# GpSimd's scatter of routed rows moved behind its norm of the batch before, in the attention pipeline of layer 1

## The chip, the cores and the metric

The kernel runs on one core of a Trainium2 chip. The metric is the device time of one execution, in microseconds. A NeuronCore has five engines with an instruction queue each: TensorE (PE), VectorE (DVE), ScalarE (ACT), GpSimd (POOL) and SyncE (SP, which here only issues DMAs). They meet through semaphores.

## The reference

A model of two layers over x of 8 batches x 512 tokens x 128 features, in float32. Each layer has an attention block and a feed-forward block, both behind a layer norm that is modulated by vectors of the batch:

```
h = _layernorm(x) * (1 + ca) + sa
x = x + ga * _L1_attn_ref(h, ...)
h = _layernorm(x) * (1 + cb) + sb
x = x + gb * _L1_ffn_ref(h, ...)      # top 2 of 8 experts for each token
```

Layer 1's attention has a local part (windows of 64 tokens, 16 heads of 8 features), a global part (128 keys: a convolution's output and a fixed memory), a gate that mixes the two, and an output projection. Its feed-forward sends each token to 2 of 8 experts.

## The kernel before

Every engine's program is written out by hand, with explicit semaphores. Each layer has two stages: a pipeline over the 8 batches that does the attention, the second norm and the routing, and then a loop over blocks of 128 routed rows that does the experts. Between them stands a DRAM array `slots`: each token's normed row goes twice into it, to the place that the router gave it, by GpSimd's indirect DMAs (the scatter; 8 DMAs of 128 rows a batch).

The change is in layer 1's pipeline. `attention_rows(step)` runs `step(i)` for i = -2 to 9, and each engine has its own `step`. Within a step the engines work on different batches: f = i + 2 (first norm), a = i + 1 (keys, global scores), i (attention), b = i - 1 (output projection, residual, second norm), c = i - 2 (modulation, routing, scatter). The order of the calls in a `step` is the order in the engine's queue.

The parts that touch the change:
- VectorE, `residual(b)` (L952, then L491 and L495): adds the projection to X and takes the statistics `mv`.
- GpSimd, `ln_scale` and `normalise(b)` (L1039, L1041, L1048): waits for `mv`, makes `veps`, `rstd` and the normed `xh`.
- VectorE, `modulate(c)` (L959, L961), second call of its next step: writes `h2`, the first half of the payload `pay`, from `xh`.
- VectorE, `router` and `place` (to L569): write weights and destinations into `pay` and `slot`. ScalarE's `second_copy` (L1193) makes the payload's second half.
- GpSimd, `scatter(1, c, k)` (L1059): 4 indirect DMAs for each k, from `pay` by `slot`. `scattered(1, c)` waits until all 8 have landed and adds one to `pay_free`.
- VectorE, behind `modulate` in its step: `max_local(i, 0)` (L914), `global_keys`, `add_front`, `max_local(i, 1)`.
- TensorE, in its step: `score_local(i, 0)` (L1831), `attend_global(i, 0)` (L1904, L1906), `h2_T(c)` (L1496), `again_global(i, 1)` (L1867).
- GpSimd, at the start of its next step: `local_keys` (L1139, L1141), `gated_out` (L1146), `difference` (L1152).

The lines that carry the order:

```
# VectorE, modulate(b)
v.wait_ge(S["c_xh2"], 4 * b + 4)
v.wait_ge(S["pay_free"], NB + b + 1)
# TensorE, h2_T(b), then again_global(i, 1) through bank_free with k = 1
t_.wait_ge(S["c_h2"], 2 * b + 2)
t_.wait_ge(S["c_mx"], b * UNITS + (HG - 1 + k) * NHG + g + 1)
# GpSimd, before its loops; then in scattered(l, b)
p.sem_inc(S["pay_free"], 1)
p.wait_ge(S["scattered"], (b + l * NB) * SCAT + SCAT)
```

SyncE stores X and loads the next X and `mrow` behind `c_h2`.

Of the kernel before, what the change touches and what calls it, by code (L numbers as in the profile page):

```python
# [58 lines left out]
def build(nc, io):  # L59
    nc.disable_value_cache = True  # L60
    with ExitStack() as ctx:
# [227 lines left out]
        def ok(b):  # L289

            return 0 <= b < NB
# [37 lines left out]
        def settled(eng):  # L329

            eng.sem_inc(S["settled"], 1)
# [700 lines left out]
        def _(p):  # L1032
            G_ = nc.gpsimd

            def ln_scale(s_stats, s_rs, b, veps=veps, mv=mv, rstd=rstd):

                p.wait_ge(S[s_stats], 8 * b + 8)
                settled(p)
                G_.tensor_scalar(veps[:, :], mv[:, :, 1], LN_EPS, None, ALU.add).then_inc(S[s_rs], 1)  # L1039
                p.wait_ge(S[s_rs], 2 * b + 1)  # L1040
                G_.tensor_tensor(rstd[:, :], veps[:, :], nhalf[:, :], ALU.pow).then_inc(S[s_rs], 1)  # L1041
                p.wait_ge(S[s_rs], 2 * b + 2)

            def normalise(s_xh, b, xh=xh, x=x, mv=mv, rstd=rstd):
                for t in range(NT):
                    if t == 0:
                        settled(p)
                    G_.tensor_scalar(xh[:, t, :], x[:, t, :], mv[:, t, 0:1], rstd[:, t:t + 1], ALU.subtract,  # L1048
                                     ALU.mult).then_inc(S[s_xh], 1)
            def scatter(l, b, k):  # L1050

                if k == 0:
                    p.wait_ge(S["a_h2" if l == 0 else "c_h2"], 2 * b + 2)
                    p.wait_ge(S["q_f"], (b + l * NB) * Q_STEPS + Q_STEPS)
                else:
                    p.wait_ge(S["copied"], b + l * NB + 1)
                settled(p)
                for t in range(NT):
                    p.indirect_dma_start(io["slots"], bass.IndirectOffsetOnAxis(ap=slot[:, k, t:t + 1], axis=0),  # L1059
                                         pay[:, k, t, :], None).then_inc(S["scattered"], 16)  # L1060

            def scattered(l, b):

                p.wait_ge(S["scattered"], (b + l * NB) * SCAT + SCAT)
                p.sem_inc(S["pay_free"], 1)
# [36 lines left out]
            def step(i, p_, units, prev, nxt, prev2):  # L1102
                a, b, c, q = i + 1, i - 1, i - 2, 1 - p_
                for j in range(DH):
                    if nxt and j == 0:
                        norm_first(a)
                    if units:
                        received(i, j, not prev)
                    if prev and j == 1:

                        p.wait_ge(S["load_b0"], 32 * b + 32)
                        G_.tensor_tensor(owg[:, :], wa0[:, W_O, :], mrow[:, M_GA, :], ALU.mult).then_inc(S["a_owg"], 1)
                    if prev2 and j == 1:
                        scatter(0, c, 0)
                    if prev2 and j == 2:
                        scatter(0, c, 1)
                    if prev and j == 3:
                        p.wait_ge(S["a_y1"], b + 1)
                        G_.tensor_tensor(y1, y1, gss[q], ALU.mult).then_inc(S["a_y"], 1)
                    if prev2 and j == 4:  # L1120
                        scattered(0, c)
                    if prev and j == 5:
                        ln_scale("ln2_st", "ln2_rs", b)
                        normalise("a_xh2", b)
                    if nxt and j == 6:
                        decay(a, q)
                    if prev and j == 7:
                        ln_scale("a_st3", "a_rs3", b)
            recurrent_rows(p, front, step)
            results(0)  # L1130

            def norm_front(b):
                ln_scale("ln1_st", "ln1_rs", b + NB, vepsf, mvf, rstdf)
                normalise("c_xh1", b, xhf, xf, mvf, rstdf)

            def local_keys(b, q):

                p.wait_ge(S["c_xT"], b + 1)
                G_.tensor_tensor(xmk[q][:, 0, :], xTs[q], mask4[:, 0:1].to_broadcast([P, T]), ALU.mult).then_inc(S["c_xm"], 1)  # L1139
                for r in range(1, HG):  # L1140
                    G_.tensor_scalar(xmk[q][:, r, :], xTs[q], mask4[:, r:r + 1], None, ALU.mult).then_inc(S["c_xm"], 1)  # L1141

            def gated_out(b):

                p.wait_ge(S["load_k"], 32 * b + 32)
                G_.tensor_tensor(owg[:, :], wo1[:, :], mrow[:, M_GA, :], ALU.mult).then_inc(S["c_owg"], 1)  # L1146
                G_.tensor_tensor(obg[:, :], outb[:, :], mrow[0:1, M_GA, :], ALU.mult).then_inc(S["c_owg"], 1)

            def difference(b, q):
                p.wait_ge(S["c_nev"], b * 4 + 4)  # L1150
                p.wait_ge(S["c_ng"], b + 1)
                G_.tensor_tensor(dT, lgT[q][:, 1, :], lgT[q][:, 0, :], ALU.subtract).then_inc(S["c_dl"], 1)  # L1152

            def step(i):
                a, b, c, f = i + 1, i - 1, i - 2, i + 2
                if ok(a):
                    local_keys(a, a % 2)
                if ok(b):
                    gated_out(b)
                    difference(b, b % 2)  # L1160
                if ok(f):
                    norm_front(f)
                if ok(c):
                    scatter(1, c, 0)
                    scatter(1, c, 1)
                if ok(b):
                    ln_scale("ln2_st", "ln2_rs", b + NB)
                    normalise("c_xh2", b)
                if ok(c):
                    scattered(1, c)  # L1170
            p.wait_ge(S["prep_v"], MASKS)
            attention_rows(step)
            results(1)

# [925 lines left out]
```

## Time and profile before

| | us |
|---|---|
| median of 3 runs | 1555.27 (1548.62 to 1555.5) |
| the profiled execution | 1554.8 |
| its span | 1553.0 |
| mean granted clock | 0.869 of full |

### The profile page before, as it was taken

The numbers are of one execution on the slowest core, as the hardware profiler recorded it, in microseconds if no ns is written. First come the engines' busy times: TensorE is split into PE (matmuls) and PEld (weight loads), VectorE is DVE, ScalarE is ACT, GpSimd is POOL, SyncE is SP. The second block draws the span as 40 slices with busy tenths as digits, with TensorE's granted clock in tenths as the row PEclk, the third lists the DMA queues.
The fourth block names the chain that finished last, engine by engine and source line by source line (L and its number), as shares of the span: only waits on it lengthen the run. The fifth ranks groups of instructions, "written<-read, shape, count | busy, mean of one in ns | idle before, by whom it ended". The sixth has DMA issues, their size and how long they took to land.

```text
span 1553.0 us, 21238 instructions
## 1 busy us (share of the span) xinstructions
PE 1238.0 (80%) x7028; PEld 727.7 (47%) x7028; DVE 882.0 (57%) x2210; ACT 485.6 (31%) x1089; POOL 603.1 (39%) x628
## 2 busy tenths in 40 slices
PE   2677777767776459984999999999995389999991
PEld 1344443444444235652465566555654245555550
DVE  3447877887875422224355767675643445665655
ACT  0223222232222125650323433443340034444440
POOL 1335655655643414554212435444333212222220
PEclk8789989989987579995779999999895599999996
DMA  7001011011011153222010111110001241111105
GB/s 262 21 0 37 21 55 38 21 57 36 22 49 33 38 178 117 74 65 85 8 37 30 59 34 57 45 34 30 22 29 34 61 151 35 36 38 34 39 20 171
DMA packets 93986, 85.77 MB, mean 55 GB/s; under 512 B 10265, under 2 KB 85402, under 8 KB 92970
## 3 DMA queue, kind: packets, MB, share of 16 engines
q1 hardware_dynamic: 84922, 65.93, 13.9%
q0 software_dynamic: 8704, 17.97, 3.6%
q8 instruction: 58, 0.95, 0.3%
q10 hardware_dynamic: 256, 0.53, 0.2%
q14 instruction: 46, 0.38, 0.1%
HBM read 55.93 MB, written 30.07 MB: 55 GB/s over the span
## 4 chain that ended last, share of the span: by engine, by line
PE 45%; DVE 3%; issue 2%; ACT 2%; POOL 1%; DMA 1%; SPq 1%; POOLq 0%; ACTq 0%; DVEq 0%
PE bank L1686 8%; PE bank L1922 4%; PE bank L1819 4%; PE bank L1672 4%; PE bank L1867 3%; PE bank L1696 2%; PE bank L1874 2%; PE bank L1904 2%; PE bank L1831 2%; PE bank L1893 2%; PE bank L1680 2%; PE bank L1906 2%; PE bank L1936 1%; PE bank L1889 1%; PE bank L1503 1%
## 5 line engine op out<-in xcount | busy, mean ns | idle before, releaser
L1059 POOL DMA_INDIRECT slots<-pay,slot x128 | 134.9, 1054 | 118.5 <-issue 94.2
L1576 PE MATMUL bank<-consts,region 128*128 128x128 f32 x512 | 81.7, 309 | 109.9 <-POOL region L1096 109.8
L1074 POOL DMA_INDIRECT y<-region,xin x80 | 76.7, 959 | 195.4 <-ACT region L1303 175.1
L1576 PEld LDWEIGHTS bank<-consts,region 128*128 128x128 f32 x512 | 72.2, 213 | 154.7 <-POOL region L1096 125.3
L1686 PE MATMUL bank<-wgl,rows 128*128 x288 | 138.5, 603 | 5.8 <-ACT rows L1286 5.8
L1096 POOL TENSOR_TENSOR region<-region 128x512 f32<-128x512 f32 x64 | 83.9, 1313 | 138.8 <-DVE region L773 120.5
L907 DVE TENSOR_REDUCE rows<-bank 128x4 f32<-128x512 f32 x128 | 79.5, 684 | 76.5 <-PE bank L1819 76.5
L1286 ACT ACTIVATE rows<-bank 128x256 f32<-128x256 f32 x216 | 80.9, 383 | 101.5 <-PE bank L1680 100.4
L1074 POOL DMA_INDIRECT y<-hh,region x64 | 61.3, 958 | 120.0 <-ACT hh L1303 105.3
L634 DVE TENSOR_TENSOR rows<-bank,w0uv 128x512 f32<-128x512 f32 x72 | 49.7, 691 | 96.5 <-PE bank L1686 87.0
L1422 ACT ACTIVATE w0uv<-bank 128x512 f32<-128x512 f32 x128 | 66.1, 602 | 108.7 <-PE bank L1874 108.7
L626 DVE TENSOR_TENSOR rows<-region,bank 128x256 f32<-128x256 f32 x72 | 30.3, 421 | 113.0 <-ACT region L1291 113.0
L1680 PEld LDWEIGHTS bank<-consts,rows 128*128 128x128 f32 x432 | 57.8, 142 | 74.6 <-issue 50.4
L1222 ACT ACTIVATE region<-bank 128x512 f32<-128x512 f32 x64 | 38.3, 598 | 152.5 <-PE bank L1568 150.4
L1680 PE MATMUL bank<-consts,rows 128*128 128x128 f32 x432 | 80.3, 274 | 6.7 <-DVE rows L637 6.7
L1672 PE MATMUL bank<-w0uv,rows 128*128 x144 | 78.3, 631 | 1.0 <-ACT rows L1282 0.8
L1922 PEld LDWEIGHTS bank<-region,w0uv 128*128 128x128 f32 x512 | 69.7, 219 | 16.0 <-issue 15.4
L1922 PE MATMUL bank<-region,w0uv 128*128 128x34 f32 x512 | 72.5, 302 | 0.5 <-ACT w0uv L1424 0.5
L914 DVE TENSOR_REDUCE maxl<-bank 128x8 f32<-128x512 f32 x64 | 39.7, 684 | 56.0 <-PE bank L1831 56.0
L1686 PEld LDWEIGHTS bank<-wgl,rows 128*128 128x128 f32 x288 | 49.6, 192 | 44.9 <-issue 44.8
L1039 POOL TENSOR_SCALAR vepsf<-mvf 128x4 f32<-128x4 f32 x16 | 9.7, 609 | 155.1 <-DVE mvf L495 145.1
L1672 PE MATMUL bank<-w,rows 128*128 x144 | 67.1, 610 | 0.8 <-ACT rows L1282 0.8
(306 smaller groups left out, 2682.5 us busy)
## 6 DMA issues: line engine op xcount, KB each, us to landing
xin<-slots SPq DMA_DIRECT2D x80, 65.0 KB
region<-slots SPq DMA_DIRECT2D x64, 65.0 KB
mrow<-mods SPq DMA_DIRECT2D x16, 256.0 KB, 3.9
xres<-x SPq DMA_DIRECT2D x16, 256.0 KB, 2.3
wgl<-in_wgl SPq DMA_DIRECT2D x1, 4096.0 KB, 14.5
rows<-y SPq DMA_DIRECT2D x8, 512.0 KB
wgl<-y SPq DMA_DIRECT2D x8, 512.0 KB, 7.5
wgl<-in_x SPq DMA_DIRECT2D x8, 256.0 KB, 3.0
```

What stands on the lines that cost most here:

```text
L907: V.tensor_reduce(maxg[:, t, g * QD:g * QD + HG], bank[g].rearrange("p (h k) -> p h k", h=HG), axis=AX, op=ALU.max).then_inc(S["c_mx"], 1)
L1059: p.indirect_dma_start(io["slots"], bass.IndirectOffsetOnAxis(ap=slot[:, k, t:t + 1], axis=0), pay[:, k, t, :], None).then_inc(S["scattere ...
L1074: p.indirect_dma_start(io["y"], bass.IndirectOffsetOnAxis(ap=xins[par][:, h, k, P + 1:P + 2].bitcast(U32), axis=0), bYs[par][:, h, k, :], ...
L1096: G_.tensor_tensor(pr[:, j % 2, :], st[:, j % 2, :], rS[:, j % 2, :], ALU.mult).then_inc(S["a_pr"], 1)
L1286: A.activation(bT[:, k, :], bank[5 + k % 2][:, 0:2 * P], ACT.Copy).then_inc(m(s_out), 1)
L1422: A.activation(expT[k % 2][:, g, :], bank[g], ACT.Exp, scale=SCALE).then_inc(S["c_exp"], 1)
L1576: ins = M(bank[7][:, tile(t)], pr[:, j % 2, tile(t)], center, start=(j == 0 and t == 0), stop=(j == DH - 1 and t == NT - 1), skip_group_ch ...
L1672: M(bank[k][:, :], bxT[:, h % 2, tile(k)], w, start=True, stop=True).then_inc(m("up"), 1)
L1680: ins = nc.tensor.transpose(bank[5 + k % 2][:, tile(c)], src[:, k, tile(c)], ident)
L1686: ins = M(bank[k][:, :], bT[:, k, tile(c)], wgl[:, bass.ds(ex_of[h][k], 1), c, :].squeeze(1), start=c == 0, stop=c == FC - 1)
L1819: M(bank[g], xTs[p][heads(g), tile(t)], gmk[p][heads(g), :, :], start=True, stop=True).then_inc(S["c_S"], 1)
L1922: ins = M(bank[UNIT_BANK[l][t]][:, o:o + 2 * (2 * DH + 1)], expT_l[l][:, t, h, :, :].rearrange("p k q -> p (k q)"), values_l[:, 2 * l + t, ...
```

## The change

On GpSimd, in `step` of layer 1's pipeline, the two calls of `scatter` for batch c move from ahead of `ln_scale` and `normalise` for batch b to behind them. `scattered` stays where it was, now directly behind.

```
             def step(i):
                 ...
                 if ok(f):
                     norm_front(f)
-                if ok(c):
-                    scatter(1, c, 0)
-                    scatter(1, c, 1)
                 if ok(b):
                     ln_scale("ln2_st", "ln2_rs", b + NB)
                     normalise("c_xh2", b)
                 if ok(c):
+                    scatter(1, c, 0)
+                    scatter(1, c, 1)
                     scattered(1, c)
```

## Rows read from the trace of the kernel before

**Rows 1.** The page, busy time by engine.

```profile
PE 1238.0 (80%) x7028; PEld 727.7 (47%) x7028; DVE 882.0 (57%) x2210; ACT 485.6 (31%) x1089; POOL 603.1 (39%) x628
```

**Rows 2.** Busy time by stretch, cut where `modulate` starts (L959); last columns: granted clock, DMA.

```profile
857.33:909.13 51.80, 51.70 (x497) 30.01 (x493) 36.61 (x100) 20.93 (x44) 25.86 (x28) 1.00 0.15 48
909.13:962.25 53.12, 53.02 (x497) 30.80 (x493) 36.53 (x101) 20.92 (x44) 25.07 (x28) 0.97 0.16 47
...
1065.86:1120.63 54.77, 54.67 (x493) 32.26 (x489) 32.40 (x88) 20.15 (x43) 18.68 (x20) 0.93 0.08 26
1120.63:1171.46 50.83, 49.69 (x441) 31.26 (x434) 22.31 (x71) 19.09 (x40) 14.90 (x17) 0.84 0.09 28
1171.46:1203.14 31.68, 15.93 (x49) 10.72 (x47) 10.50 (x49) 3.43 (x8) 14.84 (x17) 0.50 0.13 42
```

**Rows 3.** GpSimd's timeline: start, duration, operation, [idle before, releaser].

```profile
885.91 1.12 POOL L1059 DMA_INDIRECT slots<-pay,slot  x1 [0.17 <-issue]
...
894.97 0.96 POOL L1059 DMA_INDIRECT slots<-pay,slot  x1 [0.30 <-issue]
898.96 0.23 POOL L1039 TENSOR_SCALAR veps<-mv 128x4 f32<-128x4 f32 x1 [3.03 <-DVE mv L495]
...
900.54 3.14 POOL L1048 TENSOR_SCALAR xh<-x,mv,rstd 128x128 f32<-128x128 f32 x4 [0.22 <-POOL rstd L1041]
...
952.35 3.14 POOL L1048 TENSOR_SCALAR xh<-x,mv,rstd 128x128 f32<-128x128 f32 x4 [0.22 <-POOL rstd L1041]
...
1109.09 3.13 POOL L1048 TENSOR_SCALAR xh<-x,mv,rstd 128x128 f32<-128x128 f32 x4 [0.22 <-POOL rstd L1041]
```

**Rows 4.** VectorE's timeline, the start of a step.

```profile
909.13 0.69 DVE L959 TENSOR_TENSOR pay<-xh,mrow 128x512 f32<-128x512 f32 x1
909.86 0.69 DVE L961 TENSOR_TENSOR pay<-pay,mrow 128x512 f32<-128x512 f32 x1
912.77 2.48 DVE L914 TENSOR_REDUCE maxl<-bank 128x8 f32<-128x512 f32 x4 [2.22 <-PE bank L1831]
```

**Rows 5.** The chain that ended last, around 914 and 1127 us.

```profile
913.59 0.86 PE bank L1906 x8
914.45 0.59 PE bank L1496 x4
915.04 1.39 PE bank L1867 x8
...
1127.49 1.39 PE bank L1867 x8
```

**Rows 6.** GpSimd's and VectorE's timelines in the pipeline's last steps.

```profile
1159.75 3.13 POOL L1048 TENSOR_SCALAR xh<-x,mv,rstd 128x128 f32<-128x128 f32 x4 [0.22 <-POOL rstd L1041]
...
1197.33 0.95 POOL L1059 DMA_INDIRECT slots<-pay,slot  x1 [0.30 <-issue]
...
1199.92 3.14 POOL L1048 TENSOR_SCALAR xh<-x,mv,rstd 128x128 f32<-128x128 f32 x4 [0.22 <-POOL rstd L1041]
...
1156.46 0.38 DVE L495 BATCH_NORM_AGGREGATE mv<-stats 128x2 f32<-128x6 f32 x4
...
1196.23 0.38 DVE L495 BATCH_NORM_AGGREGATE mv<-stats 128x2 f32<-128x6 f32 x4
```

**Rows 7.** Landings: GpSimd's timeline and the chain that ended last.

```profile
1224.35 0.96 POOL L1059 DMA_INDIRECT slots<-pay,slot  x1 [0.30 <-issue]
...
1224.32 3.45 DMA slots<-in_padrows
...
1524.91 0.96 POOL L1074 DMA_INDIRECT y<-region,xin  x1 [0.30 <-issue]
...
1524.91 2.23 DMA y<-region,xin
```

**Rows 8.** TensorE's timeline at a pause, and the stretch behind it by engines.

```profile
592.31 0.65 PE L1661 MATMUL bank<-consts,xin 128*128 128x128 f32 x4 [3.06 <-DMA xin<-slots]
...
593.00:596.00 3.00, 2.89 (x12) 1.66 (x11) 0.03 (x1) 1.28 (x4) 1.03 (x2) 0.68 0.50 133
```

More of the change, by code:

```diff
@@ L1162, in step @@
                     norm_front(f)
-                if ok(c):
-                    scatter(1, c, 0)
-                    scatter(1, c, 1)
                 if ok(b):
@@ L1169, in step @@
                 if ok(c):
+                    scatter(1, c, 0)
+                    scatter(1, c, 1)
                     scattered(1, c)
```

## The prediction

> **What bounds the kernel now.** The page comes first: TensorE is busy 80% of the span and no other engine over 57% [rows 1]. An average says nothing about one stage, so I cut the attention pipeline of layer 1 at the starts of L959, the first of the two multiplies in VectorE's `modulate`, which opens each step [rows 2]. A full step takes 51.80 us and TensorE is busy 51.70 of them. Any time for which TensorE is held there is lost. The last two stretches are different: in the one from 1171.46 TensorE is busy half of the time and its clock stands at 0.50, which is the 1.2 GHz level; there a chain runs through all engines, and every delay on it counts in full.
>
> Then GpSimd's timeline [rows 3]. In the step shown (i = 2) it issues the eight scatters from 885.91 to 895.93 (10.02 us, one each 1.26 us), and sits idle until VectorE's `mv` statistics come; the norm runs from 898.96 to 903.68 (4.72 us). `modulate` of the next step starts at 909.13 [rows 4]. So between the end of the norm and its reader lie 5.45 us. That is the slack that the change uses up.
>
> **The change, part by part.** No instruction is added or taken away. The eight scatters and the wait on `slot` and `copied` move behind the norm of batch b; the wait for the scatters' landing (`scattered`) stays last.
>
> *What it frees.* In the full steps nothing: the norm waited 3.03 us for VectorE with GpSimd idle, so it cannot start sooner. Only in steps 7 and 8 it can, where the scatters ran past the statistics. In step 8 `mv` of the last batch is ready at 1196.61 while the last scatter ends at 1198.28; the norm can end at 1196.61 + 0.10 + 4.72 = 1201.43 in place of 1203.06. In step 7 the same gives 1156.84 + 0.10 + 4.72 = 1161.66 in place of 1162.88 [rows 6].
>
> *What it delays.* `modulate(c)` waits for `c_xh2` and also for `pay_free`. The counter begins at 1, has 9 after layer 0, and `modulate` of batch c asks for 9 + c: the scatter of batch c - 1, issued in the step before. So seven `modulate` calls (batches 1 to 7) wait for a scatter that now starts behind the norm. From the end of the norm the gate opens after 0.17 (the pause ahead of the first scatter) + 10.02 (eight scatters) [rows 3] + the landing + the hops. For the landing the nearest row is the kernel's last indirect DMA of GpSimd: its instruction ends at 1525.87 and the transfer at 1527.14, so 1.27 us [rows 7]. From above it is bounded by the last scatter of layer 1, which ends at 1225.31 and must have landed before SyncE passes on from the pad rows, that end at 1227.77: 2.46 us [rows 7]. I take 1.27, since it is a direct reading, and 0.15 for the two semaphore hops (an estimate). Together 11.61 us.
>
> The Trainium skill, "DMA: Bandwidth & Descriptors", section "Anatomy of one DMA — SWDGE (gpsimd) path", gives a fixed cost of some 2.0 us for a DMA that GpSimd issues. By it the six gates that cost anything below would each open up to 0.73 us later, and the sum would be an estimated 4.4 us more, about 1586. The row is the nearer thing, and the sum goes by it.
>
> *From a late `modulate` to a late TensorE.* VectorE is in order: behind `modulate` (1.42 us, 909.13 to 910.55) stand `max_local(i, 0)` with four reductions (2.48 us) [rows 4]. TensorE, in order too, has `h2_T(c)`, which waits for `modulate`, and then `again_global(i, 1)`, which takes each bank when its local maximum is read. Before, this part ends at 916.43, that is 7.30 us after the start of `modulate`, and TensorE never waited [rows 5]. If `modulate` decides, it ends 1.42 + 0.03 + 2.48 + a quarter of 1.39 = 4.28 us after its start. So TensorE can bear 7.30 - 4.28 = 3.02 us of delay, and the rest is lost:
> - step 3: the gate opens at 903.68 + 11.61 = 915.29, 6.16 after 909.13; lost 3.1.
> - step 4: the norm ends at 955.49 [rows 3], 6.76 before its `modulate` (the clock had fallen between); gate 4.85 late; lost 1.8.
> - steps 5 and 6 repeat step 3 in gap and in length: lost 3.1 each.
> - step 7: the norm ends at 1112.22 [rows 3], the gate opens 1123.83, 3.20 after 1120.63 [rows 2]. There the chain had TensorE at this point until 1128.88, 8.25 after the start of `modulate` [rows 5], for the clock was low; 3.20 - (8.25 - 4.28) is under zero: lost 0.
> - step 8: gate at 1161.66 + 11.61 = 1173.27 against 1171.46: 1.8, all of it lost, as `h2_T` follows in TensorE's queue at once.
> - step 9: gate at 1201.43 + 11.61 = 1213.04 against 1203.14: 9.9, lost whole. In this step nothing else is left to run: `modulate`, transpose, router, place, scatter and the experts are one chain.
>
> Sum: 3.1 + 1.8 + 3.1 + 3.1 + 0 + 1.8 + 9.9 = 22.8 us, 11.1 in the full steps and 11.7 in the two last.
>
> *What else is behind the moved waits.* On GpSimd: `local_keys` of the next batch, which now starts after the landing; its reader is `score_local` of the next step. Then `gated_out` and `difference`, whose readers are the projection and `mix`, in the second half of a step of 51.80 us. On SyncE the store of X and the loads of X and `mrow` wait for `modulate` and start some 5 us later; their readers are again `gated_out` and `residual`. On VectorE `global_keys` and `add_front` follow; they end before TensorE has the second local scores, as both are moved alike. On ScalarE the copy of `h2T` follows TensorE. So I cost all of this at nothing; its cover is half a step, some 25 us by the order of the queues, and a delay of 5 to 12 us stays under it.
>
> *The clock.* TensorE now pauses in a full step from 5.32 us after the old start of `modulate` (914.45) to 1.45 after the new one, 6.16 - 3.87 = 2.3 us, and then works only as fast as VectorE's reductions. Before, a pause of 3.06 us in the experts of layer 0 was followed by a clock of 0.68 over the next 3 us [rows 8]. A fall costs: the step from 909.13 (0.97) took 53.12 in place of 51.80, that is 1.3 us; the one from 1065.86 (0.93) took 54.77, some 3.0 us [rows 2]. I take two falls in the four pausing steps at the mean, 2.15: 4.3 us. The bounds are no fall and four of 3.0, 0 to 12 us.
>
> 22.8 + 4.3 = 27.1. The profiled execution took 1554.8 us (span 1553.0, 1.8 around it), half a microsecond under the median of 1555.27. 1554.8 + 27.1 gives **1582 us**, 1.7% slower.
>
> **The rivals.**
> - *The full steps hide it.* If VectorE's order or TensorE's slack is more forgiving than I read it, only steps 8 and 9 count: 1554.8 + 11.7 = 1566.5. For it speaks that TensorE has work of 5.3 us queued ahead of `h2_T`. Against it: 6.16 is over the 3.02 that it can bear, and TensorE has no idle time later in a step to give it back.
> - *The clock falls at each gate.* 22.8 + 4 x 3.0 = 34.8, 1590; with a landing of 2.46 in six gates, 1.19 more each, 7.1 more, 1597. For it speaks the fall behind the pause of 3.06. Against it: the new pause is shorter, and part of the slow time would run under VectorE's reductions. The Trainium skill, "TensorE: Matmul & The Clock Gate", section "HAM oscillation — how this bites in real kernels", describes just that: a kernel that waits once in each tile pays for the clock again in each. The trace agrees as to the one pause of 3.06 us.
> - *The gate opens in time: not slower.* If eight scatters and the landing fitted in the 5.45 us, the only effect would be the earlier last norm, 1.6 us, and some 1553. It decides at (5.45 - 0.17 - 1.27 - 0.15) / 8 = 0.48 us a scatter; the rows say 1.26, in both full and empty steps. It would also need the counter to ask for an older scatter than I count.
>
> **How the numbers follow.** Likeliest case 0.64, its own range 1575 to 1590 (no fall, to three falls of 2.15 with a landing of 2.0, the middle of what is open). The clock at each gate 0.16; full steps hidden 0.12; gate in time 0.04; something that I do not see 0.04, half of it slower. The range from 1566 to 1597 leaves out about 2 in 10 at most. A measurement of this kernel can tell 0.5%, about 8 us, from no change. Faster by more than that 0.02, within it 0.05, slower 0.93.
>
> **What would show it.** In the changed profile: on GpSimd the norm at the same distance behind `mv`, the first scatter 0.17 us behind the norm, and `local_keys` 11 to 12 us behind the norm's end. On VectorE idle time before L959 of about 5 us in steps 3 to 6, and about 10 us more in the last. On TensorE a wait of 2 to 3 us ahead of L1496 and short waits at L1867 on the maxima, once in each of four or five steps, and full steps of 55 us in place of 51.8. The sum is wrong if the landing differs much from 1.27 us, if the clock falls more or less often, or if the last gate costs other than 10 us; the sign is wrong only if L959 does not wait.

## The result, and the profile after

The changed kernel takes 1597.17 us (median of 10 runs, 1590.71 to 1609.61) beside 1553.28 us before (10 runs, 1546.52 to 1563.45). The ratio is 1.029, with a 95% interval of 1.0253 to 1.0328: slower by 44 us. I had forecast 1582, with a range of 1566 to 1597; the median lies just above its upper end. The sign and the place were right; the loss is 1.6 times what I gave. The profiled execution took 1597.9 us, 43.1 more than the one before.

The page of the changed kernel, span and busy time [rows 1]:

```profile
span 1596.1 us, 21238 instructions
PE 1257.6 (79%) x7028; PEld 736.7 (46%) x7028; DVE 886.0 (56%) x2210; ACT 485.9 (30%) x1089; POOL 605.4 (38%) x628
```

The pipeline, cut where `modulate` starts, as in [rows 2]: length, busy time of TensorE, its weight loads, VectorE, ScalarE and GpSimd, then granted clock, share of the DMA engines, GB/s.

```profile
857.07:915.50 58.43, 57.02 (x561) 32.99 (x557) 36.57 (x100) 23.81 (x51) 24.41 (x26) 1.00 0.14 43
915.50:977.18 61.68, 59.39 (x489) 35.50 (x493) 37.73 (x100) 20.93 (x44) 25.97 (x27) 0.83 0.14 41
977.18:1034.29 57.11, 54.13 (x501) 30.56 (x493) 37.74 (x101) 20.93 (x44) 26.51 (x27) 1.00 0.14 44
1034.29:1094.90 60.61, 58.26 (x481) 35.10 (x485) 37.72 (x100) 20.93 (x44) 25.98 (x27) 0.83 0.09 27
1094.90:1152.82 57.92, 57.41 (x441) 33.00 (x441) 33.11 (x88) 17.27 (x36) 21.01 (x21) 0.82 0.08 24
1152.82:1204.31 51.49, 47.65 (x440) 29.27 (x436) 22.30 (x72) 19.84 (x42) 14.38 (x17) 0.87 0.09 27
1204.31:1245.89 41.58, 14.55 (x44) 9.68 (x44) 10.59 (x49) 2.68 (x6) 14.32 (x17) 0.54 0.10 32
```

The seven stretches sum to 388.8 us, where before they took 345.8 (857.33 to 1203.14). The 43.0 us between them are all but 0.1 of the difference of the spans, so all else in the kernel can be left alone. The first five steps are 3 to 9 us longer each, three of them at a mean clock of 0.82 or 0.83, and the last stretch is 41.58 in place of 31.68.

GpSimd's timeline in the step of [rows 3]; the last row is the first instruction behind the wait for the landing:

```profile
903.58 1.11 POOL L1059 DMA_INDIRECT slots<-pay,slot  x1 [0.17 <-issue]
...
913.09 0.96 POOL L1059 DMA_INDIRECT slots<-pay,slot  x1 [0.30 <-issue]
915.54 1.55 POOL L1139 TENSOR_TENSOR region<-hT,mask 128x512 f32<-128x512 f32 x1 [1.49 <-DMA slots<-pay,slot]
```

The norm ended at 903.41, the scatters run from 903.58 to 914.05, and `modulate` starts at 915.50: 12.09 us behind the norm. I had said 11.61. One scatter took 1.47 us here instead of 0.96, which is nearly all of the rest; landing and both hops took 1.45 (I said 1.42). Five of the seven gates stand at 11.6 to 12.1.

VectorE's timeline [rows 4] at a step's start, and then the last `modulate`; the brackets now name the queue of GpSimd, at its wait for the landing:

```profile
977.18 0.69 DVE L959 TENSOR_TENSOR pay<-xh,mrow 128x512 f32<-128x512 f32 x1 [4.65 <-POOLq L1065]
977.91 1.41 DVE L961 TENSOR_TENSOR pay<-pay,mrow 128x512 f32<-128x512 f32 x1
979.35 2.48 DVE L914 TENSOR_REDUCE maxl<-bank 128x8 f32<-128x512 f32 x4
...
1245.89 0.69 DVE L959 TENSOR_TENSOR pay<-xh,mrow 128x512 f32<-128x512 f32 x1 [16.58 <-POOLq L1065]
```

`modulate` waits at 6 of the 7 gates, 41.8 us in all, 16.58 of them at the last, where 6.53 were idle already before. The surprise is the second multiply: 1.41 us, where it took 0.69.

The chain that ended last, through the same gate [rows 5]: the last scatter's transfer, then `again_global(i, 1)` (L1866) and the matmuls that take off the maximum (L1873), lines of the changed kernel:

```profile
973.60 3.44 DMA slots<-pay,slot
...
980.10 2.48 PE bank L1866 x7
982.58 0.26 PE bank L1873 x3
982.85 0.17 PE bank L1866
983.01 0.86 PE bank L1873 x5
```

The block ends at 983.87, that is 6.69 us behind the start of `modulate`. Before, the same block ended 8.16 behind it: 916.43 of [rows 5] and 0.86 more of the matmuls that take off the maximum (L1874 there). So TensorE can bear 1.47 us, not 3.02.

TensorE's timeline at the first gate, and the stretches around it by engines (the clock is the third number from the end):

```profile
917.70 1.00 PE L1495 MATMUL bank<-consts,pay 128*128 128x128 f32 x4 [3.50 <-DVE pay L961]
```

```profile
912.00:915.00 3.00, 2.19 (x29) 0.42 (x16) 0.00 (x0) 0.02 (x1) 1.74 (x2) 1.00 0.20 67
915.00:918.00 3.00, 0.30 (x2) 0.31 (x3) 2.43 (x3) 0.00 (x0) 2.46 (x2) 0.98 0.00 0
918.00:921.00 3.00, 3.00 (x13) 2.47 (x15) 3.00 (x6) 0.60 (x1) 3.00 (x3) 0.50 0.31 87
921.00:924.00 3.00, 3.00 (x13) 1.22 (x6) 2.02 (x3) 0.00 (x0) 1.70 (x1) 0.50 0.66 175
```

TensorE waits 3.50 us for `modulate`, and the clock goes to 0.50, its 1.2 GHz level. Read in slices of 1 us from the first to the sixth `modulate` behind the first norm (857 to 1153), the clock stands at the lower level for 61.4 us in five falls, from 918, 952, 1037, 1071 and 1129; before (857 to 1121) the slices show 3.4 us from 949 and most of a fall of 10.2 us from 1113 [rows 2].

### The profile page after: what moved, and what is told of

Same layout as the page of the kernel before. It is cut to its first block, busy times and chain, and to the rows that moved or that the text cites. A ratio compares the mean times of both kernels' runs of the same rounds, so it can differ in the third digit from the quotient of the medians.

```text
span 1596.1 us, 21238 instructions
## 1 busy us (share of the span) xinstructions
PE 1257.6 (79%) x7028; PEld 736.7 (46%) x7028; DVE 886.0 (56%) x2210; ACT 485.9 (30%) x1089; POOL 605.4 (38%) x628
## 4 chain that ended last, share of the span: by engine, by line
PE 39%; POOL 4%; DVE 4%; issue 4%; DMA 2%; ACT 1%; SPq 1%; POOLq 0%; DVEq 0%; ACTq 0%
PE bank L1685 8%; PE bank L1671 4%; PE bank L1818 4%; PE bank L1866 3%; POOL slots L1059 3%; PE bank L1695 2%; PE bank L1921 2%; PE bank L1873 2%; PE bank L1903 2%; PE bank L1679 2%; PE bank L1830 2%; PE bank L1905 2%; PE bank L1892 1%; DMA slots<-pay,slot 1%; PE bank L1500 1%
## 5 line engine op out<-in xcount | busy, mean ns | idle before, releaser
L1921 PEld LDWEIGHTS bank<-region,w0uv 128*128 128x128 f32 x512 | 74.6, 232 | 19.8 <-issue 19.1
L1921 PE MATMUL bank<-region,w0uv 128*128 128x34 f32 x512 | 77.5, 314 | 0.5 <-ACT w0uv L1423 0.5
```

What stands on the lines that cost most here:

```text
L1921: ins = M(bank[UNIT_BANK[l][t]][:, o:o + 2 * (2 * DH + 1)], expT_l[l][:, t, h, :, :].rearrange("p k q -> p (k q)"), values_l[:, 2 * l + t, ...
```

## The experiments

Executions of one kernel spread over some 20 us, and most of these experiments move less. I therefore read each from its trace, as the time from the first `modulate` to the last (before: 345.8 us; changed: 388.8), and give the timing beside it, as the ratio to the kernel before with its 95% interval. There is one trace of each kernel, so a difference of a few us in this time can also come from where the clock happens to fall. Lines of the rows are those of each kernel. None leaves out a part of the computation; the filling matmuls write values that are overwritten.

**1 and 2. The last step alone, and all but the last.**

```
+                late = i == NB            # e_last;   e_full: i != NB
-                if ok(c):
+                if ok(c) and not late:
+                    scatter(1, c, 0)
+                    scatter(1, c, 1)
                 if ok(b):
                     ln_scale("ln2_st", "ln2_rs", b + NB)
                     normalise("c_xh2", b)
+                if ok(c) and late:
+                    scatter(1, c, 0)
+                    scatter(1, c, 1)
```

> Scatter behind the norm in the last step with a norm (i = 8) alone, ahead of it in all others. Theory A (the delays of the gates add up, the last one costs what the chain is late): 9.9 us over before, the `modulate` of the last batch 9.9 us later, and nothing moved ahead of it. Rival B (the loss lies in a general slowdown of the pipeline, a share in each step): under 6 us.

> The complement: the scatter behind the norm in all steps but the last with a norm. Theory A: the rest of the 43.9 us of the change, 34 us over before, of which some 20 us are stretches at a TensorE clock of 0.5 behind the pauses. Rival B: the two parts do not add up, 25 us or less, since with the last step in the old order the tail takes back some of the delay.

The last stretches of the kernel with the last step alone:

```profile
1114.17:1164.73 50.56, 49.42 (x441) 30.75 (x434) 22.29 (x72) 19.07 (x40) 14.89 (x17) 0.84 0.09 28
1164.73:1206.16 41.43, 15.65 (x49) 10.20 (x47) 10.90 (x50) 3.43 (x8) 14.29 (x17) 0.54 0.10 32
```

355.4 us in all, +9.6; the last stretch has 41.43, which is 9.75 over that of [rows 2], and all before it is as it was. (Timing: ratio 1.004, 1.0004 to 1.0077.) Theory A holds: this term of the sum was right to 0.3 us. The complement, its first two stretches and its last:

```profile
864.76:923.22 58.46, 57.02 (x561) 33.00 (x557) 36.58 (x100) 23.81 (x51) 24.23 (x26) 1.00 0.14 43
923.22:984.80 61.58, 59.22 (x489) 35.53 (x493) 37.72 (x101) 20.93 (x44) 26.00 (x27) 0.83 0.14 41
...
1210.46:1241.55 31.09, 15.02 (x44) 10.09 (x44) 10.72 (x49) 3.29 (x8) 14.26 (x17) 0.50 0.13 42
```

376.8 us, +31.0 where I expected 34, and the last stretch has nothing of it (31.09). (Timing: 1.0164, 1.0083 to 1.0245.) 9.6 + 31.0 = 40.6 of 43.0: the parts add up but for 2.4. The falls of the clock lie elsewhere in this execution (two from 1018 and 1032, where the change has 1037 and 1071); that they make the 2.4 is likely and not shown.

**3. Four scatters ahead, four behind.**

```
                 if ok(c):
                     scatter(1, c, 0)
-                    scatter(1, c, 1)
                 if ok(b):
                     ln_scale("ln2_st", "ln2_rs", b + NB)
                     normalise("c_xh2", b)
                 if ok(c):
+                    scatter(1, c, 1)
                     scattered(1, c)
```

> Four of the eight scatters ahead of the norm, four behind. Theory A (a gate costs only what exceeds the slack): the gate opens 0.2 + 5.0 + 1.5 = 6.7 us behind the norm, 1.2 us later than `modulate` started before, which TensorE does not feel; no pause, so no new fall of the clock; only the last gate costs, some 5 us. Total +5 us. Rival B (the cost goes with the number of scatters that moved): half of 43.9, +22 us.

The first two stretches and the last:

```profile
860.23:913.60 53.37, 53.27 (x509) 31.45 (x506) 36.63 (x100) 22.26 (x47) 24.59 (x26) 1.00 0.15 47
913.60:965.36 51.76, 51.66 (x483) 29.24 (x481) 37.49 (x100) 19.60 (x42) 26.83 (x28) 0.97 0.16 49
...
1176.31:1212.94 36.63, 15.76 (x49) 10.55 (x47) 10.52 (x50) 3.43 (x8) 14.89 (x17) 0.55 0.12 36
```

`modulate` came 7.0 us behind the norm, TensorE did not pause (53.27 of 53.37 busy), and the next stretch gave the delay back: 53.37 + 51.76 = 105.13, beside the 104.92 of [rows 2]. The last stretch is 36.63, +4.95. In all 352.7, +6.9: near theory A's 5, and not half of 43. The other 1.9 us lie in the full steps and are not separated. The timing is too wide to add to it (1.0122, 1.0048 to 1.0195; four runs, two at 1564 and two at 1581 and 1583).

**4 and 5. A second payload buffer, in the new order and in the old.** The buffer is the experts' input tile `xin`, which is free in this stage.

```
+        pays = (pay, xin_)        # layer 1 takes pays[b % 2]
 # modulate(b)
-                v.wait_ge(S["pay_free"], NB + b + 1)
+                v.wait_ge(S["pay_free"], NB + max(b, 1))
 # place(1, b), ahead of its writes to pay and slot
+                    v.wait_ge(S["pay_free"], NB + b + 1)
```

> The changed order, with a second payload buffer, so that `modulate` waits for the scatter of two batches before, and `place` for that of one. Theory A (the whole loss comes through `modulate`'s wait for `pay_free`): as before the change or up to 2 us under it, +0 to -2 us; full steps of 51.8 us. Rival C (the scatters' descriptors or transfers themselves, beside VectorE's and GpSimd's work at the start of a step, cost part of it): 5 to 20 us over before.

> The order of before, with the second payload buffer. All theories: as before the change, within 1 us; it is the control for the run with the changed order and the second buffer, and shows what the buffer does by itself.

GpSimd's timeline of the new order with two buffers, and VectorE's in the same microseconds:

```profile
1015.20 0.96 POOL L1064 DMA_INDIRECT slots<-pay,slot  x1 [0.30 <-issue]
1016.46 0.95 POOL L1064 DMA_INDIRECT slots<-pay,slot  x1 [0.30 <-issue]
```

```profile
1015.93 0.61 DVE L940 TENSOR_TENSOR hh<-bank,recl 64x128 f32<-64x128 f32 x2
1016.57 0.69 DVE L964 TENSOR_TENSOR xin<-xh,mrow 128x512 f32<-128x512 f32 x1
```

`modulate` (L964 here) runs at 1016.57 while GpSimd is in the fifth of eight scatters. The order is the changed one and nearly all of the loss is gone: 346.8 us from first to last, +1.0 (I expected 0 to -2), against +43.0; the old order with two buffers gives 345.4. Timings: 1.0026 (0.9991 to 1.0061) and 1.0026 (0.9986 to 1.0066). So the loss comes through the wait for `pay_free`, and the scatters as such cost 1 us or so where they now stand. Theory C, with its 5 to 20 us, falls.

**6. One gate alone.**

```
+                late = i == 3        # the rest as in 1
```

> The scatter behind the norm in step 3 alone, so one gate, in step 4. Theory A: `modulate` of batch 2 starts some 5 us late, TensorE is held some 3 to 4 us, and if the clock falls in or behind the pause, 3 to 5 us more: 4 to 9 us over before. Rival B: no effect that can be measured, since later steps give it back.

The stretch that ends at the gate, and the one behind it; then the clock right behind the gate, and some 35 us later:

```profile
918.23:976.66 58.43, 57.02 (x561) 32.99 (x557) 36.48 (x100) 23.80 (x51) 23.65 (x26) 1.00 0.15 43
976.66:1033.72 57.06, 54.76 (x429) 32.58 (x429) 37.74 (x101) 18.05 (x37) 28.01 (x29) 0.82 0.14 44
```

```profile
978.00:982.00 4.00, 3.14 (x12) 2.54 (x16) 3.97 (x7) 0.60 (x1) 4.00 (x4) 0.67 0.24 66
982.00:986.00 4.00, 4.00 (x17) 2.22 (x11) 2.19 (x3) 0.82 (x2) 2.72 (x3) 0.50 0.61 184
...
1014.00:1018.00 4.00, 4.00 (x19) 2.50 (x18) 1.83 (x4) 0.28 (x1) 2.12 (x3) 0.50 0.15 50
1018.00:1022.00 4.00, 4.00 (x56) 3.13 (x63) 3.33 (x14) 0.00 (x0) 1.04 (x2) 0.50 0.02 4
```

355.9 us, +10.1 for one gate, more than the 4 to 9 that I expected. (Timing: 1.0057, 1.0011 to 1.0103.) The clock stood low for 10.2 us from 979, and again for 10.2 from 1013, where the kernel before shows one fall of 3.4 us in its first four steps.

**7. One gate with its pause filled.**

```
 # TensorE, h2_T(b), bank 4 being free; b == 2 here
+                        for _ in range(3):
+                            for t in range(NT):
+                                M(bank[4][:, tile(t)], center, ident, start=True, stop=True)
                 t_.wait_ge(S["c_h2"], 2 * b + 2)
```

> One gate, in step 4, with 12 filling matmuls in its pause. With one gate and the pause open, the clock stood at half for 10.2 us at 3 us behind the gate and for 10.2 us again 34 us later. Theory D: with the pause filled both are gone (the later one is the first one's child) but for a fall of 3.4 us, and from first to last `modulate` it takes 355.9 - 5 = 351 us. Rival G (the later fall has its own cause, the shifted end of the step): the later one stays, 354 us.

```profile
910.12:968.13 58.01, 57.91 (x561) 33.79 (x557) 36.45 (x100) 23.81 (x51) 23.22 (x26) 0.97 0.15 44
968.13:1018.60 50.47, 50.37 (x461) 30.02 (x453) 37.74 (x101) 18.04 (x37) 28.01 (x29) 1.00 0.16 49
```

No fall behind the gate, and none of 10 us later in the step either: the two stretches take 58.01 + 50.47 = 108.48 in place of 115.49. The pause brought both falls here, as far as one trace of each kernel shows, and the timings go the same way; rival G falls for this case. In all 344.7 us, which is under the 351 that I expected and under the kernel before, since the clock was kinder in the last steps too (the stretch from 1123.49 to 1171.24 took 47.75 where [rows 2] has 50.83). Against two steps at full clock the filled gate costs 108.48 - 2 x 51.80 = 4.9 us and the open one 115.49 - 2 x 51.80 = 11.9; the 0.97 in the first row says that one short fall is still in the 4.9. (Timing: 0.9997, 0.9964 to 1.0029.)

**8 and 9. All gates, the pauses filled with 20 and with 12 matmuls.** The lines of 7, for b of 1 to 4, with `range(5)` and `range(3)`.

> The change, with 20 more 128x128 matmuls on TensorE (3.0 us at the upper clock) into the free bank 4, ahead of the transposes that wait for `modulate`, in steps 3 to 6. They work in what was a pause. Theory D (the falls of the clock come from the pauses and cost some 20 us of the 43.9): 10 to 20 us faster than the change, and no stretch at 0.5 within 15 us of a gate. Rival E (the clock falls whatever TensorE does in the pause, and the pause itself is the loss): within 3 us of the change, or slower.

> As the filled run, with 12 filling matmuls in place of 20 (2.8 us by the filled run's chain, where 20 took 4.66). They end before `modulate` does. Theory D (pauses of over 2 us bring the falls): pauses of under 1 us, no fall of 10 us at half clock behind a gate, and from the first to the last `modulate` about 378 us, as in the filled run. Rival (it was the work of 4.66 us that helped, not the missing pause): the falls are back, some 388 us.

A full step of the first, and its filling work in the chain (the trace has two records for each of these matmuls):

```profile
915.54:972.08 56.54, 56.44 (x535) 34.35 (x534) 37.78 (x101) 20.91 (x44) 25.92 (x27) 1.00 0.15 44
```

```profile
971.31 4.66 PE bank L1944 x40
```

378.0 us, 10.8 under the change. Three of the steps behind the first gate have a clock of 0.97 or more. Theory D holds, at the lower end of its size: the lower level stood for 13.6 us up to the sixth `modulate` in place of 61.4, and these 47.8 us less gave 10.8 back, not 24. The filling took 4.66 us and not the 3.0 that I expected, and ended after `modulate`; but the block behind it ended 6.7 us behind the start of `modulate`, as in the changed kernel, so it cost next to nothing itself. (Timing: 1.0245, 1.0183 to 1.0306, where the change has 1.029; too wide to tell them apart.) A step at full clock takes 56.54, which is 4.74 over 51.80 and not the 3.1 of my sum.

With 12 matmuls, a step:

```profile
977.89:1036.07 58.18, 58.08 (x526) 34.69 (x522) 37.72 (x100) 20.92 (x44) 25.91 (x27) 0.91 0.14 43
```

383.5 us, between the two; I had expected 378. No fall comes within 15 us behind a filled gate, but one of 10.2 us some 34 us behind each of the first four gates (954, 1012, 1070, 1128). So not only the pause makes the later fall. It stands where the kernel before had its fall of 3.4 us, around the projection; why it is longer here is open. A step with such a fall is 1.6 us longer (58.18 against 56.54), not the 5.1 that half of 10.2 would be. (Timing: 1.0201, 1.0119 to 1.0282.)

**10. `local_keys` apart from `modulate`.**

```
 # GpSimd, local_keys(b)
                 p.wait_ge(S["c_xT"], b + 1)
+                if b >= 3:
+                    p.wait_ge(S["c_h2"], 2 * (b - 3) + 2)
```

> The change, with GpSimd's `local_keys` held until `modulate` is done, so that the two no longer start on the same landing. Theory F (the second multiply of `modulate` takes 1.41 us in place of 0.69 because GpSimd's `local_keys` runs beside it): L961 back at 0.69 us in all steps, and 3 to 4 us less than the change in all, 1593. Rival: L961 stays at 1.41 us, because its inputs or PE's reads slow it; no difference.

```profile
923.88 0.69 DVE L959 TENSOR_TENSOR pay<-xh,mrow 128x512 f32<-128x512 f32 x1 [6.13 <-POOLq L1065]
924.60 0.69 DVE L961 TENSOR_TENSOR pay<-pay,mrow 128x512 f32<-128x512 f32 x1
```

The second multiply is back at 0.69 us in all steps. In the changed kernel both engines had started on the same landing, and slowed each other: `local_keys`' first instruction took 1.55 us, where it takes 1.04, and of `modulate` only the second multiply was slow, the one that started while `local_keys` was running. At the gate of 915.50 the times read as if the two engines took turns: the first multiply ended at 916.19, GpSimd's at 917.09, the second multiply at 917.64. Closeness alone does not decide it: with the old order the second multiply took 0.69 in some steps and 1.18 in others (three of them in `e_last`, where one such step, from 1007.60, took 51.80 us all the same). The total hardly moved, 387.7 us (timing 1.0237, 1.0183 to 1.0291), and the clock was low for long, as the pause at its first gate and the step behind it show:

```profile
925.35 0.66 PE L1497 MATMUL bank<-consts,pay 128*128 128x128 f32 x4 [2.25 <-DVE pay L961]
```

```profile
923.88:985.25 61.37, 59.73 (x429) 34.93 (x429) 37.01 (x101) 18.04 (x37) 25.47 (x27) 0.75 0.14 41
```

This pause is 2.25 us, the length that I had forecast, and the clock fell at 927, 1.9 us behind it, for 10.2 us, and from 961 for 20.5. The one other pause of this kernel's full steps (2.27 us, to 1044.76) was followed in the same way, from 1047 and 1081.

**11. Both: 12 filling matmuls, and `local_keys` apart.**

> The same 12 matmuls, and `local_keys` held behind `modulate`. Theory F (the slow second multiply, 0.72 us, stands on TensorE's path at each gate): L961 at 0.69 us, steps 0.7 us shorter, 375 us from the first to the last `modulate`. Rival: the next gate gives nothing back, since GpSimd's norm, not TensorE, sets it: no difference to the run with the 12 matmuls alone.

A step with little of the clock in it:

```profile
1032.59:1088.48 55.89, 55.73 (x507) 32.69 (x506) 37.04 (x100) 20.93 (x44) 25.52 (x27) 0.97 0.10 30
```

379.5 us, against 383.5 with the filling alone. Its step at a clock of 0.97 took 55.89, 0.65 under the 56.54 of experiment 8, and from `modulate` to the end of the next norm 44.27 against 44.96. TensorE's block ended 5.97 us behind the start of that `modulate` (at 1038.56), where in the changed kernel it was 6.69. So the slow multiply costs 0.7 us in each gated step. I had expected 375 in all; the falls make the rest. (Timing: 1.0175, 1.0109 to 1.024.)

**12. Two buffers, the new order in the last step alone.** That is one of the two places where the old order held the norm; the other, step 7, which the expectation leaves out, was held 1.2 us by the prediction's reading of [rows 6].

> Two payload buffers, and the scatter behind the norm in the last step alone. Only there the norm was held by the scatter. All theories: the last gate is gone and the norm of the last batch starts 1.6 us sooner; 344 us from the first to the last `modulate`, 1.6 us under before the change, which is too little for the timing to show.

```profile
1176.75:1206.48 29.73, 15.45 (x49) 10.21 (x47) 10.57 (x50) 3.42 (x8) 6.47 (x9) 0.56 0.09 26
```

29.73 us in the last stretch in place of 31.68, and 343.7 in all: 2.1 under before, and 1.7 under the old order with two buffers (345.4). The timing cannot see it (0.9997, 0.9959 to 1.0034), so it is not shown to be faster than before; its stretch is the shortest of all runs.

## Why the prediction was wrong in size

**Right.** That nothing is gained, since the norm waited for VectorE. That `modulate` waits for the scatter of one batch before; experiments 4 and 5 show that all but 1 us or so of the loss comes through it. The gate's place, 11.61 us behind the norm (11.6 to 12.1 at most gates), and the landing of 1.27 us with its hops: the 2.0 us of the Trainium skill, "DMA: Bandwidth & Descriptors", section "Anatomy of one DMA — SWDGE (gpsimd) path", would have put each gate later: of the six gates that waited, five opened 1.45 to 1.52 us behind the last scatter, hops included, and one 2.63. The row was the better guide. The last gate: 9.9 forecast, 9.90 measured. The rival that the full steps hide it fell with experiment 2, the rival that the gate opens in time with every trace.

**Wrong: what TensorE can bear.** I wrote that it "can bear 7.30 - 4.28 = 3.02 us". It bears 1.47. The 4.28 was a sum of durations from a trace in which `modulate` never started at the same instant as `local_keys`; I named `local_keys` as queued behind the moved wait and asked only for its readers, not for what it would run beside. That is 0.72 us a gate (experiments 10 and 11). Another 0.8 us lies in the handing over of four banks one by one from VectorE to TensorE, in which I had allowed for the last bank only a quarter of 1.39 us: without the slow multiply the block ends 5.97 us behind `modulate`, where my sum has 4.28 and 0.86 for L1874. Which instruction takes it, no run separates. The run with 20 filling matmuls measures the sum without most of the pauses: +32.2 us, against my 22.8, so 9.4 us are missing. The margin makes 4 x 1.55 = 6.2 of them. At step 7, which I gave for nothing because TensorE was slow there before, some 1.6 more are lost: from the end of the norm of step 6 to that of step 7 the filled run takes 51.00 us (1131.27 to 1182.27) and the kernel before 50.66 (1112.22 to 1162.88), where I had counted on 1.2 less. The low clock that had covered this gate (1113 to 1123) ended at 1144 in the filled run, just before its `modulate` at 1144.59. The other 1.6 no run separates.

**Wrong: the clock.** I allowed "two falls in the four pausing steps", 4.3 us. There were five falls of 10 to 20 us. Filling the pauses gave back 10.8 us, 6.5 more than I allowed. (That 22.8 + 9.4 + 10.8 gives the 43.0 that were lost is no proof, since both added terms are differences to the filled run.) Each pause of 2.25 to 3.54 us that the traces hold ahead of `h2_T` in the full steps was followed by a fall within 2 us: five of about 3.5 (the change, `e_full`, `e_one`) and two of 2.25 and 2.27 (`e_apart`). Those of 1.5 us or less (up to 979 and 1097 in the change, up to 987 in `e_full`) were followed by none within 15 us. I had judged my pause of 2.3 us milder than the 3.06 us of [rows 8]. In the changed kernel it came out at 3.5, by the slow multiply (0.72) and the slow scatter (0.48); but the step failed before that, for in `e_apart` the pause had the forecast length and the clock fell each time. The Trainium skill, "TensorE: Matmul & The Clock Gate", section "HAM oscillation — how this bites in real kernels", says that a kernel which waits in each tile pays for the clock in each; the traces agree for these seven pauses, and experiment 7 shows cause and effect for one gate. It was my second rival, at 0.16, and it should have been the likeliest case; even its 1590 lacked what the margin cost.

**What I had not asked.** A fall costs less than half its length here: 10.8 us for 47.8 at the lower level. A part of it runs while GpSimd scatters and TensorE would have waited anyway: in the changed kernel the fall from 952 ended at 962, and the pause at the next gate was 1.49 us and not 3.5. How much of a fall is hidden in this way, no run separates.

**Open.** Why a fall comes 34 us behind a gate in some steps whose pause is filled, the 0.8 us of the handing over, and what decides between 0.69, 1.18 and 1.41 us for the second multiply.

## What to carry to other kernels

Before a wait is moved, find every reader that it guards, and ask from where to where the slack runs: here the norm and the scatter were both needed by the next `modulate`, and putting the longer one last made them a chain. A margin that is summed from durations holds only if nothing else starts on the same event; look at what else the late semaphore lets go. And where TensorE is full, a pause of a few microseconds costs the clock as well, so the price can be more than twice that of the wait alone: against two steps at full clock, one gate cost 4.9 us with its pause filled and 11.9 with it open.

## What the runs showed of the hardware

- VectorE's second multiply of `modulate` (128x512 float32, in place in `pay`) took 1.41 us when it started while GpSimd's multiply of 128x512 was running, and 0.69 when that was held back; GpSimd's took 1.55 and 1.04. The first multiply, 0.04 us ahead of GpSimd's, took 0.69 both times.
- An indirect DMA of 128 rows of 520 bytes was seen as landed, by GpSimd and then VectorE, 1.45 to 1.64 us after its instruction ended at most gates, and 2.4 to 3.2 us at three.
- TensorE's clock fell to 0.50 for 10.2 us at a time, twice in a step, after a single pause of 3.5 us (`e_one`), and 12 matmuls whose results are overwritten kept it up (`e_one_fill`). Pauses of 2.25 and 2.27 us were each followed by a fall as well (`e_apart`).
